# A graph network with experts on one core: the choice of nodes or-ed by operations of one tensor and a scalar

## The chip, the core and the metric

The kernel runs on one core of a Trainium2 chip. The metric is the device time of one execution in microseconds (us). The engines are PE (matrix products), DVE (vector), ACT (scalar), POOL (GpSimd) and SP (which issues DMAs). They work side by side and wait for one another by semaphores.

## The reference

The input is 1250 nodes of 768 numbers and 40000 edges. After a layer norm, three graph-attention layers of four heads each run over the same input, and their outputs are joined and projected; this is added to x. Then comes the part that the change touches, a layer of eight experts over the normed x2:

```python
logits = xf @ gate_weight.T                       # 1250 x 8
scores = softmax(logits, axis=-1).T
vals, idx = top_k(scores.reshape(-1), 2 * 1250)   # the 2500 best of all 10000 pairs
gate = zeros(8 * 1250).at[idx].add(vals).reshape(8, 1250)
h = gelu(einsum('sd,edh->esh', xf, w1) + b1)
y = einsum('es,esd->sd', gate, einsum('esh,ehd->esd', h, w2) + b2)
```

So of the 10000 pairs of node and expert the 2500 with the highest score are chosen, however they fall on the experts, ties by order.

## The kernel before, in words

The stages follow one another: counting the edges and the first encoding, turning the counts, projections, attention, the joined projection (`mix`), then `experts`. There each engine has its own program, written out in its order, and semaphores join them.

`experts` begins with the layer norm (`layernorm_turned`), the logits on PE, and the scores `sc`, 125 partitions x 80 numbers, on DVE. All 10000 scores are positive, so their float32 bit patterns order as whole numbers do. The choice of nodes finds the pattern of the 2500th score, `least`, three bits at a time from the top, in PLACES = 10 rounds on DVE (L1735 to L1745). Each round has these steps, each behind the one before by a semaphore (`step`):

- L1736: `cand`, seven candidates, is `least` or-ed with the seven digits of this place, a row of the table `digits_i`. `least` is one int32 number per partition, read again and again for all seven.
- L1739: for each of the seven, DVE compares the 80 scores of each partition with the candidate and sums what reaches it into `count`. The last of them releases PE.
- L1932 (PE): a product with a matrix of ones adds `count` over the partitions, in `ex_ps`.
- L1743: the number of candidates that at least 2500 scores reach is the digit.
- L1744: the digit times the place gives `bit`.
- L1745: `least` is or-ed with `bit`.

Then come one more count (L1747), five rounds of the same kind for ties in float32 (L1753 to L1763: `cand2` at L1755, the counts at L1757), the gates (L1767), the lists of nodes for each expert (L1782 to L1831), and `seated`, the semaphore at L1831 on which POOL waits before it gathers the first nodes. After it the tiles of 128 chosen nodes go through the experts' two products.

Beside the choice POOL has other work. It runs `split_low` for the first two experts, L1500 for w1 and L1502 for w2: the low part of the weights is the weight less its rounded part, a subtraction of two tensors in SBUF of 128 x 2304 numbers. Each waits for ACT's rounded part (L1642, L1646), and ACT for the load. The second expert's loads are issued by SP (L1509, L1512) when POOL has done with the first expert's, and the third expert's when it has done with the second's. DVE makes the low parts of the later experts, from the tiles of the second expert on.

Near the start of the kernel (L371) POOL makes such low parts too, of 128 x 768 numbers, in `count_and_encode`, beside operations of DVE on 80 x 40 numbers (L546 to L550):

```python
step(dve.tensor_scalar(hit[:, 0, :], buck[:, :], float(BD - 1), minmax[:, 0:1], ALU.add, ALU.is_ge))
step(dve.tensor_scalar(hit[:, 1, :], buck[:, :], minmax[:, 1:2], None, ALU.is_le))
```

Of the kernel before, what the change touches and what calls it, by code (L numbers as in the profile page):

```python
# [4 lines left out]
ALU = mybir.AluOpType  # L5
# [11 lines left out]
P = 125  # L17
# [1312 lines left out]
DIGITS = 7  # L1330
# [11 lines left out]
def experts(nc, sem, ident, y, stats, gw_dram, w1_dram, b1_dram, w2_dram, b2_dram, out_dram, xn_dram):  # L1342

    with ExitStack() as ctx:
# [73 lines left out]
        digits_i = sb("ex_digits_i", [P, PLACES, DIGITS], I32)  # L1418
# [11 lines left out]
        least = sb("ex_least", [P, 1], I32)  # L1430
        cand = sb("ex_cand", [P, DIGITS], I32)
        bit = sb("ex_bit", [P, 1], I32)
# [71 lines left out]
        with nc.Block() as block:  # L1504
# [192 lines left out]
            def _(dve):  # L1697
# [13 lines left out]
                def step(ins):  # L1711
                    n[0] += 1
                    ins.then_inc(dstep, 1)
                    dve.wait_ge(dstep, n[0])
# [18 lines left out]


                for i in range(PLACES):  # L1735
                    step(dve.tensor_tensor(cand[:, :], least[:, :].broadcast_to([P, DIGITS]), digits_i[:, i, :],  # L1736
                                           ALU.bitwise_or))
                    for j in range(DIGITS):
                        last = dve.tensor_scalar(reached[:, j, :, :], sc[:, :, :], cand[:, j:j + 1].bitcast(F32), None,  # L1739
                                                 ALU.is_ge, ALU.add, accum_out=count[:, j:j + 1])  # L1740
                    last.then_inc(counted, 1)
                    dve.wait_ge(summed, i + 1)
                    step(dve.tensor_scalar(hits[:, :], sums, float(TAKEN), None, ALU.is_ge, ALU.add, accum_out=digit[:, :]))  # L1743
                    step(dve.tensor_scalar(bit[:, :], digit[:, :], digits_f[:, i, 0:1], None, ALU.mult))  # L1744
                    step(dve.tensor_tensor(least[:, :], least[:, :], bit[:, :], ALU.bitwise_or))  # L1745

                dve.tensor_scalar(reached[:, 0, :, :], sc[:, :, :], least[:, :].bitcast(F32), None, ALU.is_gt, ALU.add,  # L1747
                                  accum_out=count[:, 0:1]).then_inc(counted, 1)
# [344 lines left out]
```

## Time and profile before

| | |
|---|---|
| median of 3 runs | 1657.08 us (1656.92 to 1659.21) |
| profiled execution, its own time | 1659.66 us |
| its span, first to last instruction | 1657.6 us |
| around the span | 2.06 us |
| busy: PE, PE's weight loads, DVE, ACT, POOL | 82%, 73%, 67%, 28%, 11% of the span |
| mean granted clock of PE | 0.884 of full speed |

A row of a timeline gives the start and the length of an instruction in us, then engine, line of the kernel, operation, what it writes and reads, and its shape. Behind it stands in brackets how long the engine had been idle, where it had. Time that an instruction spends held up after it has begun counts as busy. The page lists instructions by the program's names: `ex_least<-ex_least,ex_bit` writes `ex_least` from both.

### The profile page before, as it was taken

To read this page: it belongs to the slowest core of one execution; us is meant where nothing else is said; L and a number is where in the kernel's file an instruction comes from. 1 tells how busy PE (TensorE), PEld (TensorE's weight loads), DVE (VectorE), ACT (ScalarE), POOL (GpSimd) and SP (SyncE) were. 2 spreads that over 40 slices of the span, in tenths; PEclk is the share of its full clock that TensorE was granted. 3 is DMA by queue.
4 is the path that set the end of the run, shared out by engine and by line. 5 is a ranking of instruction groups with operands and counts; after the bars stand their busy time and mean duration, and the time that the engine had idled before them with its cause. 6 is when DMAs were issued, how large, how long until landed. Compare 5 with 4: busy or idle time off the path is not lost. (4 is left out here: it accounts for less than half of the span.)

```text
span 1657.6 us, 22127 instructions
## 1 busy us (share of the span) xinstructions
PE 1361.1 (82%) x7252; PEld 1206.8 (73%) x7253; DVE 1107.2 (67%) x2084; ACT 466.3 (28%) x836; POOL 177.5 (11%) x288
## 2 busy tenths in 40 slices
PE   1878998779999799999999968999955156888875
PEld 1335665349999799999989967999953144878765
DVE  6787777459999699989989934333325785444542
ACT  2011111131221255554545514222112100333321
POOL 3000001110000000000000000000002201344443
PEclk9976999769999999999999987999976555999988
DMA  7001222655447368412332227211032213345531
GB/s 205 8 23 45 86 90 68 176 142 141 145 123 217 86 152 214 100 54 77 94 82 83 76 67 220 68 53 52 24 96 79 91 34 89 131 152 168 185 118 62
DMA packets 82491, 173.01 MB, mean 104 GB/s; under 512 B 16270, under 2 KB 45194, under 8 KB 80906
## 3 DMA queue, kind: packets, MB, share of 16 engines
q1 hardware_dynamic: 56274, 112.21, 23.3%
q10 hardware_dynamic: 20132, 36.64, 8.2%
q0 software_dynamic: 6000, 23.05, 4.3%
q8 instruction: 50, 0.82, 0.2%
q14 instruction: 35, 0.29, 0.1%
HBM read 128.32 MB, written 49.99 MB: 108 GB/s over the span
## 5 line engine op out<-in xcount | busy, mean ns | idle before, releaser
L1155 PE MATMUL at_acc<-at_h,at_q 125*125 125x193 f32 x2400 | 395.6, 329 | 14.3 <-DVE at_q L1104 10.4
L1155 PEld LDWEIGHTS at_acc<-at_h,at_q 125*125 125x125 f32 x2400 | 395.0, 189 | 14.9 <-issue 10.7
L1038 ACT ACTIVATE at_e<-at_e,src_score 125x1250 f32<-125x1250 f32 x120 | 160.6, 1340 | 154.6 <-DVE at_e L1092 154.4
L1104 DVE SCALAR_TENSOR_TENSOR at_q<-at_e,at_cntt 125x1250 f32<-125x1250 f32 x120 | 175.0, 1459 | 7.9 <-ACT at_e L1038 7.9
L409 PE MATMUL ps_c<-b1h,a1h 125*128 x476 | 148.8, 456 | 33.1 <-DVE b1h L593 28.5
L898 DVE CUSTOM_DVE_ANT_0 pj_junk<-as_bc,far 125x1250 bf16<-125x1250 f32 x120 | 167.0, 1459 | 9.8 <-PEq L698 9.4
L409 PEld LDWEIGHTS ps_c<-b1h,a1h 125*128 x476 | 53.5, 117 | 113.3 <-issue 91.1
L1092 DVE SCALAR_TENSOR_TENSOR at_e<-at_d_first,src_score 125x1250 f32<-125x1250 f32 x60 | 90.9, 1518 | 14.1 <-PEq L787 14.1
L593 DVE TENSOR_TENSOR b1h<-cols_q,col_t 125x1252 f16 x119 | 96.0, 807 | 0.0
L1092 DVE SCALAR_TENSOR_TENSOR at_e<-at_d_second,src_score 125x1250 f32<-125x1250 f32 x60 | 91.1, 1518 | 0.0
L1531 POOL MEMSET ex_xt_hi<- 128x24 f32 x1 | 0.1, 118 | 847.6 <-POOLq L1202 847.6
L591 DVE TENSOR_TENSOR a1h<-cells_q,near_t 125x512 f16 x119 | 54.3, 457 | 53.1 <-PE ps_c L409 48.4
L1268 DVE TENSOR_TENSOR mx_y<-mx_acc,mx_bout 125x768 f32<-125x768 f32 x10 | 9.6, 958 | 120.1 <-PE mx_acc L1313 120.1
L1313 PE MATMUL mx_acc<-mx_w_first,mx_emb_hi 128*125 128x384 f32 x400 | 88.3, 343 | 1.1 <-DVE mx_y L1268 1.1
L1235 ACT ACTIVATE mx_r<-mx_tp,mx_bias 128x125 f32<-128x125 f32 x180 | 47.1, 419 | 125.8 <-PE mx_tp L1299 125.8
L1313 PEld LDWEIGHTS mx_acc<-mx_w_first,mx_emb_hi 128*125 128x125 f32 x400 | 71.5, 188 | 1.4 <-issue 1.4
L1853 DVE SCALAR_TENSOR_TENSOR ex_yo<-ln_turn,ex_gates,ex_yg 128x768 f32<-128x768 f32 x24 | 24.4, 1017 | 69.5 <-DMA ex_yg<-out_dram,ex_iy 45.5
L1313 PE MATMUL mx_acc<-mx_w_rest,mx_emb_hi 128*125 128x384 f32 x320 | 69.6, 339 | 0.0
L507 ACT ACTIVATE cnt_sb<-ps_c 128x313 f32<-128x313 f32 x40 | 17.3, 433 | 183.6 <-PEq L414 183.6
L936 PE MATMUL pj_hp<-enc_w_hi,x_hi 128*125 128x384 f32 x240 | 62.6, 342 | 5.8 <-PEq L918 5.8
L135 PE MATMUL ln_turn<-ident,ln_xn 125*128 125x125 f32 x120 | 28.5, 421 | 43.4 <-DVE ln_xn L127 43.4
L1652 ACT ACTIVATE ex_xg_hi<-ex_ps 128x384 fp32r<-128x384 f32 x50 | 21.8, 489 | 148.8 <-PE ex_ps L1975 148.8
(299 smaller groups left out, 2513.5 us busy)
## 6 DMA issues: line engine op xcount, KB each, us to landing
ex_w<-in_w_dram SPq DMA_DIRECT2D x16, 1152.0 KB, 6.9
h_dram<-pj_ht ACTq DMA_DIRECT2D x30, 337.8 KB
agg_dram<-at_agg SPq DMA_DIRECT2D x12, 840.0 KB
mx_a_in<-agg_dram ACTq DMA_DIRECT2D x30, 336.0 KB
enc_w<-in_W_dram SPq DMA_DIRECT2D x24, 384.0 KB, 3.7
at_h<-h_dram ACTq DMA_DIRECT2D x2, 3377.5 KB
as_bc<-as_dram SPq DMA_DIRECT2D x12, 546.9 KB
at_d_first<-dd_dram SPq DMA_DIRECT2D x6, 1093.8 KB
```

The lines of the kernel that those rows point to most:

```text
L135: last = pe.transpose(turn[:, k, c // 3, (c % 3) * P:(c % 3 + 1) * P], xn[:, k, c * 128:(c + 1) * 128], ident[0:P, 0:P])
L409: last = pe.matmul(ps_c[:, k, 0:SW], a1h[:, bass.ds(n % 2, 1), :, q].rearrange("p o c -> p (o c)"), b1h[:, bass.ds(n % 2, 1), :, q].rearra ...
L591: dve.tensor_tensor(a1h[:, bass.ds(m % 2, 1), :, :].rearrange("p o c q -> p (o c) q"), cells_q[:, :, :], near_t[:, k, bass.ds(g, 1), :].br ...
L593: dve.tensor_tensor(b1h[:, bass.ds(m % 2, 1), :, :].rearrange("p o c q -> p (o c) q"), cols_q[:, :, :], col_t[:, bass.ds(g, 1), :].broadca ...
L898: dve.tensor_tensor_reduce(out=junk[:, j % 2, :], in0=as_bc[:, h % 2, :], in1=far[:, j, :], scale=1.0, scalar=-3e38, op0=ALU.add, op1=ALU.max,
L936: last = pe.matmul(hp[:, t % 2, k, 0:2 * C], x_part[:, c, ts], w_part[:, c, k * 2 * C:(k + 1) * 2 * C], start=(c == 0 and x_part is x1_hi ...
L1038: act.activation(e[:, T % EB, :], e[:, T % EB, :], ACT.Exp, bias=src_score2[:, l, i, h:h + 1]).then_inc(e_made, 1)
L1092: dve.scalar_tensor_tensor(out=e[:, T % EB, :], in0=d_bc[n % 2][:, 0, :], scalar=src_score[:, l, i, h:h + 1], in1=d_bc[n % 2][:, 1, :], op ...
L1104: dve.scalar_tensor_tensor(out=q[:, T % QB, :], in0=e[:, T % EB, :], scalar=1.0, in1=cntt[:, i, :], op0=ALU.min, op1=ALU.mult).then_inc(q_ ...
L1155: last = pe.matmul(acc[:, bank(n, b), o * CH:(o + 1) * CH], q[:, T % QB, j * P:(j + 1) * P], h_sb[:, (l * NT + i) * H + h, :], start=(i == ...
L1235: last = act.activation(r[:, a + c, :], tp[:, n, c * P:(c + 1) * P], ACT.Relu, bias=bias[:, a + c:a + c + 1])
L1313: last = pe.matmul(acc[:, o, 0:384], e_part[:, k, c, 0:P], weights(part, c)[:, o * 384:(o + 1) * 384], start=(c == 0 and e_part is emb_hi ...
```

## The change

Two lines of each of the ten rounds are written in another form. Before, both or-operations take two tensors (`tensor_tensor`); `least` is spread over the seven columns by a step of zero. After, they take one tensor and a scalar per partition (`tensor_scalar`), and the scalar is `least`, one int32 number per partition.

```diff
                 for i in range(PLACES):
-                    step(dve.tensor_tensor(cand[:, :], least[:, :].broadcast_to([P, DIGITS]), digits_i[:, i, :],
-                                           ALU.bitwise_or))
+                    step(dve.tensor_scalar(cand[:, :], digits_i[:, i, :], least[:, :], None, ALU.bitwise_or))
...
-                    step(dve.tensor_tensor(least[:, :], least[:, :], bit[:, :], ALU.bitwise_or))
+                    step(dve.tensor_scalar(least[:, :], bit[:, :], least[:, :], None, ALU.bitwise_or))
```

Lines, order, semaphores and tiles stay otherwise as they are.

## Rows read from the trace of the kernel before

**Rows 1.** Stretches: window, length, busy us (instructions) by engine, granted clock, DMA share, GB/s.

```profile
1270.00:1298.50 28.50, 2.92 (x16) 2.65 (x16) 23.44 (x66) 10.63 (x9) 20.08 (x4) 0.54 0.38 124
```

**Rows 2.** Chain that ended last, in order of time: start us, us, what.

```profile
1280.23 4.98 DVE ex_cand L1736
```

**Rows 3.** Groups by line and shape, DVE, from 1215 us on.

```profile
L1736 DVE TENSOR_TENSOR ex_cand<-ex_least,ex_digits_i 125x7 int32<-125x7 int32 x10 | 11.3, 1132 | 0.3
...
L1745 DVE TENSOR_TENSOR ex_least<-ex_least,ex_bit 125x1 int32<-125x1 int32 x10 | 5.8, 575 | 0.3
```

**Rows 4.** Single lines: count, min/median/max ns, first and last start, shape.

```profile
L1736 DVE TENSOR_TENSOR ex_cand<-ex_least,ex_digits_i x10: 166/167/5018, 1274.9 to 1317.5; 125x7 int32<-125x7 int32 x10
...
L1745 DVE TENSOR_TENSOR ex_least<-ex_least,ex_bit x10: 159/160/2325, 1277.9 to 1320.5; 125x1 int32<-125x1 int32 x10
...
L1739 DVE TENSOR_SCALAR_CACHE_REDUCE ex_reached<-ex_sc,ex_cand x70: 287/292/297, 1275.1 to 1319.0; 125x80 bf16<-125x80 f32 x70
...
L1744 DVE TENSOR_SCALAR ex_bit<-ex_digit,ex_digits_f x10: 214/214/214, 1277.6 to 1320.2; 125x1 int32<-125x1 f32 x10
...
L1755 DVE TENSOR_SCALAR ex_cand<-ex_digits_f,ex_least x5: 230/230/231, 1322.0 to 1334.5; 125x7 f32<-125x7 f32 x5
```

**Rows 5.** Timeline of POOL, 1270 to 1300 us.

```profile
1275.13 5.05 POOL L1500 TENSOR_TENSOR ex_w_lo<-ex_w,ex_w_hi 128x2304 fp32r<-128x2304 f32 x1 [50.04 <-ACT ex_w_hi L1642]
1280.14 5.04 POOL L1502 TENSOR_TENSOR ex_w_lo<-ex_w,ex_w_hi 128x2304 fp32r<-128x2304 f32 x1
1288.19 5.04 POOL L1500 TENSOR_TENSOR ex_w_lo<-ex_w,ex_w_hi 128x2304 fp32r<-128x2304 f32 x1 [3.01 <-ACT ex_w_hi L1642]
1293.20 5.03 POOL L1502 TENSOR_TENSOR ex_w_lo<-ex_w,ex_w_hi 128x2304 fp32r<-128x2304 f32 x1
```

**Rows 6.** Timeline of DVE, 1268 to 1300 us.

```profile
1274.87 0.17 DVE L1736 TENSOR_TENSOR ex_cand<-ex_least,ex_digits_i 125x7 int32<-125x7 int32 x1
...
1277.63 0.21 DVE L1744 TENSOR_SCALAR ex_bit<-ex_digit,ex_digits_f 125x1 int32<-125x1 f32 x1
1277.87 2.33 DVE L1745 TENSOR_TENSOR ex_least<-ex_least,ex_bit 125x1 int32<-125x1 int32 x1
1280.23 4.97 DVE L1736 TENSOR_TENSOR ex_cand<-ex_least,ex_digits_i 125x7 int32<-125x7 int32 x1
...
1288.24 5.02 DVE L1736 TENSOR_TENSOR ex_cand<-ex_least,ex_digits_i 125x7 int32<-125x7 int32 x1
...
1295.85 0.21 DVE L1744 TENSOR_SCALAR ex_bit<-ex_digit,ex_digits_f 125x1 int32<-125x1 f32 x1
1296.09 2.15 DVE L1745 TENSOR_TENSOR ex_least<-ex_least,ex_bit 125x1 int32<-125x1 int32 x1
1298.28 0.17 DVE L1736 TENSOR_TENSOR ex_cand<-ex_least,ex_digits_i 125x7 int32<-125x7 int32 x1
```

**Rows 7.** Timeline of DVE, then of POOL, in the first 13 us.

```profile
7.61 1.28 DVE L546 TENSOR_SCALAR hit<-buck,minmax 80x40 f32<-80x40 f32 x1
8.93 1.73 DVE L547 TENSOR_SCALAR hit<-buck,minmax 80x40 f32<-80x40 f32 x1
...
10.93 0.24 DVE L549 TENSOR_SCALAR cand<-hit,gran 80x40 f32<-80x40 f32 x1
11.08 1.78 DVE L550 TENSOR_SCALAR cand<-hit,gran 80x40 f32<-80x40 f32 x1
...
7.01 3.61 POOL L371 TENSOR_TENSOR enc_w_lo<-enc_w,enc_w_hi  x2 [0.33 <-issue]
10.99 1.84 POOL L371 TENSOR_TENSOR enc_w_lo<-enc_w,enc_w_hi  x1 [0.37 <-ACT enc_w_hi L483]
```

**Rows 8.** Timeline of POOL, ACT and SP's queue around the choice.

```profile
1392.11 0.74 POOL L1602 MEMSET ex_xg<- 128x768 f32 x1 [93.89 <-DVE ex_idx L1831]
...
1285.98 2.12 ACT L1642 ACTIVATE ex_w_hi<-ex_w 128x2304 fp32r<-128x2304 f32 x1 [8.93 <-DMA ex_w<-in_w_dram]
...
1280.27 0.39 SPq L1509 DMA_DIRECT2D ex_w<-in_w_dram  x1
```

## The prediction

> **What bounds the kernel now.** I began with the page's chain of waits and its fifth part, since DVE is only 67% busy over the whole. In the stretch that chooses the nodes DVE is busy for 23.4 of 28.5 us [rows 1], and the chain of waits runs through DVE alone there, with one piece of 4.98 us on an operation over 7 numbers [rows 2]. The groups by line and shape say how odd that is: the ten `cand` operations (L1736) average 1132 ns, the ten `least` operations (L1745) 575 ns [rows 3]. Their medians are 167 and 160 ns [rows 4], and a round that nothing disturbs lasts 3.20 us: from the `cand` at 1298.28 [rows 6] to the last one at 1317.5 [rows 4] there are six. So 11.32 - 10 x 0.167 = 9.65 us and 5.75 - 10 x 0.160 = 4.15 us are something else: 13.8 us in all.
>
> The timeline shows what. POOL runs four subtractions of 5.04 us, each with two inputs in SBUF (the low parts of the first two experts' weights): 1275.13 to 1280.18, then at once to 1285.18, and 1288.19 to 1293.23, then at once to 1298.23 [rows 5]. Four of DVE's or-operations are long, and each ends 0.02 to 0.03 us after one of POOL's: `least` at 1277.87 ends at 1280.20, `cand` at 1280.23 ends at 1285.20, `cand` at 1288.24 ends at 1293.26, `least` at 1296.09 ends at 1298.24 [rows 6]. DVE waits inside the instruction until POOL's is done, which the idle column doesn't show. What lies between keeps its time under POOL: the counting operations of L1739 take 287 to 297 ns in all seventy, and L1744, a tensor and scalars with one number per partition, takes 214 ns in all ten [rows 4], of which those at 1277.63 and 1295.85 run under POOL [rows 6].
>
> **The change part by part.** Nothing moves between engines; no DMA, semaphore or queue entry is added, and SP's and POOL's order stays. Twenty DVE instructions change form.
>
> *Their own price.* I take it from the nearest rows of the new form. For `least`, one number per partition, L1744 at 214 ns in place of 160: +0.055 us. For `cand`, 7 numbers, L1755 at 230 ns [rows 4] in place of 167: +0.063 us. Ten of each on the chain: +1.2 us. Neither row is a bitwise operation on int32; the old form costs here what float operations of its form do, so I keep the rows, with 0 (the new form as cheap as the old) and twice that, +2.4 us, as bounds.
>
> *The waits of `least`.* L1744 has the new shape, 1 number per partition from SBUF to SBUF, and ran unhindered under POOL twice. So `least` stops waiting: 2.17 + 1.99 = 4.15 us go from these places.
>
> *The waits of `cand`.* Here the change can fail. In the kernel's first microseconds three operations of just this form (a tensor of 40 numbers per partition and a scalar per partition, SBUF to SBUF) met POOL's subtractions, and all three waited: L546 took 1282 ns and L547 1733 ns, ending at 8.89 and 10.66, where POOL's two of 1.8 us end at about 8.8 and 10.62; L550 took 1782 ns and ended at 12.86, POOL at 12.83; L549, the same form without POOL ahead of it, took 240 ns [rows 7]. One second tensor fewer doesn't free an operation of 40 numbers. The question is whether 7 behave as 40 or as 1. From 1 to 7 numbers the new form gains 16 ns, where the old one gains 7 for the same step; from 7 to 40, by contrast, only 10 ns for 33 numbers [rows 4, 7]. So something besides the count changes between 1 and 7, and 7 and 40 lie on one gentle line. The rows are of different operations, so this is a hint and no proof; I take 7 as 40: `cand` still waits. That nothing waits is the other bound.
>
> The Trainium skill speaks against the change in the same way: SBUF — State Buffer, "Who interferes with whom", says that `tensor_scalar` in a two-port mode locks the port pair that GpSimd uses, and VectorE: DVE Perf Modes, "Mode 2×_2P", lets an odd count qualify when source and destination have the same one. By that rule `cand`, 7 to 7, waits and the sum is the one below; without it the sum is that of rival 1. No row of this trace shows a count of 7 under POOL in the new form.
>
> *Laid along POOL's four intervals.* From the end of one `cand` to the start of the next there are 3.04 us now (1285.20 to 1288.24 [rows 6]), 3.09 with the dearer `least`. The first `cand` starts at 1274.87, before POOL. The second is issued at 1274.87 + 3.32 = 1278.19 and waits to 1280.20. The third is issued at 1283.29 and waits to 1285.20. The fourth, at 1288.29, meets POOL's third operation, begun at 1288.19, and waits to 1293.26. The fifth, at 1296.35, waits to 1298.25. Now the fourth `cand` ends at 1298.28 + 0.17 = 1298.45 [rows 6]. So one round more is done by then: 3.20 + 0.20 us gained. After it five `cand` and six `least` pay their extra: 5 x 0.063 + 6 x 0.055 = 0.65 us. The sum is -3.40 + 0.65 = **-2.8 us**. Of the 4.15 us of waits taken from `least`, most comes back at the `cand` behind it, since POOL is still busy.
>
> *What follows.* All behind the choice hangs on this DVE chain: POOL sat idle 93.9 us until DVE released it at 1392 [rows 8]. The one thing there that doesn't move, the weights of the third expert, is loaded behind POOL's third and fourth operations, from 1293.23 on [rows 5]; it is needed only in the tiles of the second expert, over 90 us later. I charge nothing for it; if that cover were gone, the wait would be that load's, of the 5.7 us that the second expert's first load took to reach ACT (1280.27 to 1285.98 [rows 8]). PE is at the lower clock of 1.2 GHz here (0.54 granted [rows 1]), with small products only, and stays so; nothing is charged.
>
> The profiled execution took 1659.66 us, 2.06 us more than its span of 1657.6, and is 2.6 us above the median of 1657.08. The difference of 2.8 us holds against either: 1654.8 for the span, 1656.9 for that execution, and 1654.3 for the median.
>
> **Rivals.**
> 1. *Seven numbers slip through like one.* All 13.8 us go and 1.2 are paid: -12.6 us, 1644.5. For it: L1744. Against: L546, L547, L550 and the 16 ns step. Chance 0.22.
> 2. *The fourth `cand` wins its race.* It is issued only 0.10 us after POOL's third operation starts, whose start hangs on a load and ACT's copy [rows 5, 8]. If POOL is over 0.10 us later, `cand` goes first, a round is done under POOL, and by the last release six `cand` are done, not five: another 3.32 us less 0.25 for POOL's later end, in all -5.8 us, 1651.3. Against: POOL's place came out as it stands in the one execution seen, and the first release adds the dearer `cand` on DVE's side. Chance 0.15.
> 3. *Slower: DVE misses the seams.* If the new form needs more of the port than the old one and POOL's next operation takes it first, the second `cand` waits from 1278.19 to 1285.20 and the third from 1288.29 to 1298.25. Then only three `cand` are done where four are now: +3.20 - 0.20, and the extra of seven `cand` and eight `least`, +0.88: +3.9 us, 1661.0. It decides as soon as one seam, at 1280.18 or 1293.23, is missed. Against: L546 got in at the seam at 8.8 in the new form. Chance 0.06.
> 4. *The change doesn't do what it says*, say because the scalar's int32 pattern is converted before the or; then another number of nodes passes and the tiles behind it change. Without it, some late wait could also swallow the 2.8 us. No row prices the first; for the second the time is 1657. Together 0.05.
>
> **How the numbers follow.** The forecast has 0.52: 1654.3 us, its own bounds 1653.1 (the or-operations as cheap as now, 0.65 us less, and 0.5 of scatter) to 1655.5. A difference of 0.2%, 3.3 us, is about what a measurement of this kernel can tell from none. The forecast's 0.17% lies inside, but near: I give a fifth of its chance, 0.10, to faster. Faster: 0.10 + 0.22 + 0.15 = 0.47. Slower: 0.06, and 0.02 of case 4: 0.08. Same: 0.45. The range goes down to rival 1 with its cheaper bound, 1644.5 - 1.2 = 1643.3, and up to 1657.5, past the forecast and the swallowed gain; rival 3 is left out.
>
> **What would show it.** In the changed kernel's timeline `least` at about 214 ns in all ten, and four `cand` long, of about 2.0, 1.9, 5.0 and 1.9 us, each ending with a POOL subtraction; the fifth `cand` ends near 1298.25 and L1747 starts near 1317.9, not 1320.67. All `cand` near 230 ns would make the prediction wrong by rival 1; three long ones and an earlier last round, by rival 2; a `cand` of 7 us or more, by rival 3; a `least` that is long, by the step that takes L1744 for it.

## The result and the profile after

| | before | after |
|---|---|---|
| median | 1658.79 us (17 runs, 1656.81 to 1664.06) | 1654.21 us (17 runs, 1649.32 to 1658.44) |
| ratio, 95% interval | | 0.9978 (0.9970 to 0.9985) |
| profiled execution's span | 1657.6 us | 1652.2 us |

The changed kernel is 0.22% faster, 3.6 us of 1658.79 (2.5 to 5.0 by the interval). The forecast was 2.8 us, 0.17%, and a median of 1654.3. That the median came out 0.1 us beside it is luck: the median before had moved from 1657.08 to 1658.79 with more runs, and the medians lie 4.6 us apart where 2.8 were worked out; the two offsets cancel.

The timeline of DVE answers [rows 6]. Shown are the first `cand`, the first `least`, the four long `cand` and the one after them (`least` now stands on L1744):

```profile
1272.89 0.23 DVE L1736 TENSOR_SCALAR ex_cand<-ex_digits_i,ex_least 125x7 int32<-125x7 int32 x1
...
1275.96 0.21 DVE L1744 TENSOR_SCALAR ex_least<-ex_bit,ex_least 125x1 int32<-125x1 int32 x1
1276.21 2.02 DVE L1736 TENSOR_SCALAR ex_cand<-ex_digits_i,ex_least 125x7 int32<-125x7 int32 x1
...
1281.31 1.92 DVE L1736 TENSOR_SCALAR ex_cand<-ex_digits_i,ex_least 125x7 int32<-125x7 int32 x1
...
1286.32 5.03 DVE L1736 TENSOR_SCALAR ex_cand<-ex_digits_i,ex_least 125x7 int32<-125x7 int32 x1
...
1294.44 1.90 DVE L1736 TENSOR_SCALAR ex_cand<-ex_digits_i,ex_least 125x7 int32<-125x7 int32 x1
...
1299.42 0.23 DVE L1736 TENSOR_SCALAR ex_cand<-ex_digits_i,ex_least 125x7 int32<-125x7 int32 x1
```

The timeline of POOL in the same execution answers [rows 5]:

```profile
1273.15 5.05 POOL L1500 TENSOR_TENSOR ex_w_lo<-ex_w,ex_w_hi 128x2304 fp32r<-128x2304 f32 x1 [49.41 <-ACT ex_w_hi L1642]
1278.16 5.04 POOL L1502 TENSOR_TENSOR ex_w_lo<-ex_w,ex_w_hi 128x2304 fp32r<-128x2304 f32 x1
1286.27 5.04 POOL L1500 TENSOR_TENSOR ex_w_lo<-ex_w,ex_w_hi 128x2304 fp32r<-128x2304 f32 x1 [3.08 <-ACT ex_w_hi L1642]
1291.28 5.03 POOL L1502 TENSOR_TENSOR ex_w_lo<-ex_w,ex_w_hi 128x2304 fp32r<-128x2304 f32 x1
```

Each long `cand` ends with one of POOL's subtractions: 1276.21 + 2.02 = 1278.23 against the next one's start at 1278.16, 1283.23, 1291.35 and 1296.34. The prediction had them at 2.0, 1.9, 5.0 and 1.9 us; they are 2.02, 1.92, 5.03 and 1.90. No `least` is long any more. The groups by line and shape answer [rows 3] (busy us, mean ns), and the single lines [rows 4] (count, min/median/max ns):

```profile
L1736 DVE TENSOR_SCALAR ex_cand<-ex_digits_i,ex_least 125x7 int32<-125x7 int32 x10 | 12.2, 1224 | 0.4
...
L1744 DVE TENSOR_SCALAR ex_least<-ex_bit,ex_least 125x1 int32<-125x1 int32 x10 | 2.1, 214 | 0.3
```

```profile
L1736 DVE TENSOR_SCALAR ex_cand<-ex_digits_i,ex_least x10: 229/230/5028, 1272.9 to 1312.7; 125x7 int32<-125x7 int32 x10
...
L1744 DVE TENSOR_SCALAR ex_least<-ex_bit,ex_least x10: 212/214/214, 1276.0 to 1315.8; 125x1 int32<-125x1 int32 x10
```

`least` has lost all that it waited, 5.8 to 2.1 us in sum. `cand` has not: its sum went up, from 11.3 to 12.2 us. The waits, as the sums less ten medians, were 13.8 us in all and are now 12.24 - 10 x 0.230 = 9.9 us, all of them on `cand`.

Place by place, with the undisturbed length taken off, the two waits of `least` (2.17 and 1.99 us) have moved to the `cand` behind it and are little shorter there (1.79 and 1.67). One `cand` waits 4.8 us as before. The gain sits at the remaining one. Before, `least` used the moment between POOL's first two subtractions, and the `cand` right behind it waited through the whole second one, 4.80 us. Now `cand` uses that moment itself, the rest of its round runs beside POOL's second subtraction, and only the next `cand` waits, for 1.69 us. So the waits fell by 3.9 us and the forms cost 1.2 us more.

Where the 5.4 us between the two profiled executions went is read off marks in the timelines. I call **the stage** the stretch from the first `cand` to the count behind the ten rounds (L1747 before, L1746 now). The count before, the count after, and POOL's release after, from the timelines (the release before is in [rows 8]):

```profile
1320.67 0.30 DVE L1747 TENSOR_SCALAR_CACHE_REDUCE ex_reached<-ex_sc,ex_least 125x80 bf16<-125x80 f32 x1
...
1316.00 0.30 DVE L1746 TENSOR_SCALAR_CACHE_REDUCE ex_reached<-ex_sc,ex_least 125x80 bf16<-125x80 f32 x1
...
1387.46 0.74 POOL L1602 MEMSET ex_xg<- 128x768 f32 x1 [91.16 <-DVE ex_idx L1830]
```

The stage lasts 1316.00 - 1272.89 = 43.11 us, against 1320.67 - 1274.87 = 45.80 before, so 2.69 us less; 2.8 was the sum. From the count to POOL's release it is 71.5 us (71.4 before). The tail from that release to the end is 264.7 us against 265.5 [rows 8], 0.8 us less, and the first `cand` came 2.0 us earlier. In these last two parts nothing was changed, and they differ by as much among executions of one kernel: four executions of the changed kernel have their first `cand` at 1272.89, 1274.47, 1274.93 and 1274.26, and tails of 264.7, 264.1, 265.6 and 264.0 us. So the span alone shows about twice what the change does; the stage is the better ruler, and all experiments below are read by it, from the start of the first `cand` to the start of the count.

### The profile page after: what moved, and what is told of

It is laid out like the page before. It is cut to its first block and busy times, and to the rows that moved or that the text cites. A ratio compares the mean times of both kernels' runs of the same rounds, so it can differ in the third digit from the quotient of the medians.

```text
span 1652.2 us, 22127 instructions
## 1 busy us (share of the span) xinstructions
PE 1362.9 (82%) x7252; PEld 1209.4 (73%) x7253; DVE 1104.1 (67%) x2084; ACT 466.5 (28%) x836; POOL 180.4 (11%) x288
```

## The experiments

The theory: a DVE instruction is held, from its start to the end of POOL's subtraction, when it needs the second way into SBUF that DVE shares with POOL. Two tensors in SBUF need it; so does one tensor and a scalar in the form of `cand`, if there is more than one number per partition. Why a single number escapes is not shown by any run. Nor is it the count of numbers alone: the counting operations of L1739 also take a tensor, of 80 numbers, and a scalar per partition, but sum as well, and none of seventy is held [rows 4]. The theory leaves them out. The rivals lay the waits to the bitwise form, to the place in the program or to something else in `cand`.

**Half the change: `least` alone.**

```diff
-                    step(dve.tensor_tensor(least[:, :], least[:, :], bit[:, :], ALU.bitwise_or))
+                    step(dve.tensor_scalar(least[:, :], bit[:, :], least[:, :], None, ALU.bitwise_or))
```

> Only the or of least takes a scalar; cand is or-ed by two tensors as before. Theory: least, one number, never waits; cand with two tensors in SBUF waits at the same four places as the new form (about 2.1, 1.9, 5.0, 1.9 us), so all of the gain stays and cand's dearer form is saved: stage 45.80 - 3.40 + 6 x 0.055 = 42.7 us, total 3.1 us under before. Rival (both forms are needed, or the gain comes from cand): stage near 45.8 us.

The timeline of DVE in this kernel, the first `cand`, the long ors and the count:

```profile
1274.56 0.17 DVE L1736 TENSOR_TENSOR ex_cand<-ex_least,ex_digits_i 125x7 int32<-125x7 int32 x1
...
1277.81 2.08 DVE L1736 TENSOR_TENSOR ex_cand<-ex_least,ex_digits_i 125x7 int32<-125x7 int32 x1
...
1282.99 1.90 DVE L1736 TENSOR_TENSOR ex_cand<-ex_least,ex_digits_i 125x7 int32<-125x7 int32 x1
...
1287.98 4.86 DVE L1736 TENSOR_TENSOR ex_cand<-ex_least,ex_digits_i 125x7 int32<-125x7 int32 x1
...
1295.92 1.91 DVE L1736 TENSOR_TENSOR ex_cand<-ex_least,ex_digits_i 125x7 int32<-125x7 int32 x1
...
1317.18 0.30 DVE L1747 TENSOR_SCALAR_CACHE_REDUCE ex_reached<-ex_sc,ex_least 125x80 bf16<-125x80 f32 x1
```

The stage lasts 1317.18 - 1274.56 = 42.62 us, and the ratio to before is 0.9976 (0.9961 to 0.9991). `cand` with two tensors waits at the same four places and about as long (4.86 for 5.03 us, as POOL's third subtraction had begun 0.21 us ahead of it and not 0.05). By the stage, all of the gain of the change lies in the one line for `least`, and 0.5 us more; the ratios of the two kernels can't be told apart.

**Half the change: `cand` alone.**

```diff
-                    step(dve.tensor_tensor(cand[:, :], least[:, :].broadcast_to([P, DIGITS]), digits_i[:, i, :],
-                                           ALU.bitwise_or))
+                    step(dve.tensor_scalar(cand[:, :], digits_i[:, i, :], least[:, :], None, ALU.bitwise_or))
```

> Only the or of cand takes a scalar; least is or-ed by two tensors as before. The stage is read from the first cand to the count behind the ten rounds: 45.8 us before, 43.1 us with both changed. Theory (a DVE instruction waits for POOL's subtraction when it needs the second SBUF read path: two tensors in SBUF, or one tensor of more than one number taken in the two-port way): least waits at the first release as before (about 2.3 us), cand behind it waits 5 us, cand of the next round 5 us, least of the round after 2.1 us, as before, and seven later cand cost 0.063 us each: stage 46.2 us, total the same as before or 0.4 us more. Rival (the gain of the change comes from cand's new form, which waits less than the old one): stage near 43 us.

The timeline of DVE in this kernel, the first `cand`, the long ors and the count:

```profile
1272.85 0.23 DVE L1736 TENSOR_SCALAR ex_cand<-ex_digits_i,ex_least 125x7 int32<-125x7 int32 x1
...
1275.91 2.26 DVE L1744 TENSOR_TENSOR ex_least<-ex_least,ex_bit 125x1 int32<-125x1 int32 x1
1278.21 4.97 DVE L1736 TENSOR_SCALAR ex_cand<-ex_digits_i,ex_least 125x7 int32<-125x7 int32 x1
...
1286.21 5.10 DVE L1736 TENSOR_SCALAR ex_cand<-ex_digits_i,ex_least 125x7 int32<-125x7 int32 x1
...
1294.15 2.15 DVE L1744 TENSOR_TENSOR ex_least<-ex_least,ex_bit 125x1 int32<-125x1 int32 x1
...
1319.17 0.30 DVE L1746 TENSOR_SCALAR_CACHE_REDUCE ex_reached<-ex_sc,ex_least 125x80 bf16<-125x80 f32 x1
```

The same four as in [rows 6], in their old places: `least`, `cand`, `cand`, `least`. The stage lasts 1319.17 - 1272.85 = 46.32 us, and the ratio is 0.9998 (0.9988 to 1.0009). By the stage, the new form of `cand` gained nothing and cost its 0.5 us; the ratio is too wide to show so little.

**The same form, its tensor in PSUM.** The table of digits lies in a part of PSUM that is free during the choice; nothing else differs from the changed kernel.

```diff
-        digits_i = sb("ex_digits_i", [P, PLACES, DIGITS], I32)
...
         f2 = ln["turn"]
+        digits_i = f2[0:P, 1, 1, 0:PLACES * DIGITS].rearrange("p (i j) -> p i j", j=DIGITS).bitcast(I32)
```

> As the changed kernel, but the table of digits lies in PSUM, so cand reads its tensor from PSUM and only its scalar from SBUF. Theory (the wait is for the second SBUF read path): a PSUM source takes no second path, no cand and no least waits, ten rounds of 3.32 us: stage 33.2 us, total 9.9 us under the changed kernel and 12.6 us under before (ratio 0.992). Rival (the wait belongs to the written tile in SBUF, to the bitwise form on int32 or to the semaphore before it): the four long cand stay, stage 43 us.

The single line of `cand` in this kernel, and from the timeline the first `cand` and the count:

```profile
L1736 DVE TENSOR_SCALAR ex_cand<-ln_turn,ex_least x10: 224/225/226, 1274.9 to 1304.8; 125x7 int32<-125x7 int32 x10
...
1274.95 0.23 DVE L1736 TENSOR_SCALAR ex_cand<-ln_turn,ex_least 125x7 int32<-125x7 int32 x1
...
1308.08 0.30 DVE L1746 TENSOR_SCALAR_CACHE_REDUCE ex_reached<-ex_sc,ex_least 125x80 bf16<-125x80 f32 x1
```

Ten of 224 to 226 ns and none long, though POOL's four subtractions of 5.03 to 5.06 us lie beside the choice as before, from 1275.20 to 1298.51. The stage lasts 1308.08 - 1274.95 = 33.13 us and the ratio is 0.9921 (0.9904 to 0.9939). So neither the form nor the int32 nor the written tile is enough to make `cand` wait; its tensor in SBUF is what it takes. This is also what rival 1 of the prediction would have looked like, and its 12.6 us (0.76%) were sized right.

**The same form, one number at a time.** This tells a count of 7 from a count of 1, with everything in SBUF.

```diff
-                    step(dve.tensor_scalar(cand[:, :], digits_i[:, i, :], least[:, :], None, ALU.bitwise_or))
+                    for j in range(DIGITS):
+                        last = dve.tensor_scalar(cand[:, j:j + 1], digits_i[:, i, j:j + 1], least[:, :], None, ALU.bitwise_or)
+                    step(last)
```

> As the changed kernel, but cand is made by seven or-operations of one number each. Theory (a single number per partition does not take the two-port way): none waits. Six more instructions per round, each started 0.07 to 0.13 us behind the one before: 4 to 8 us more over ten rounds; stage 33.2 + 4 to 8 = 37 to 41 us, total 1 to 8 us under before. Rival (a tensor-and-scalar or of cand waits whatever its count, for its place in the program): waits of some 10 us stay on top, stage 47 to 51 us.

The single line of `cand` in this kernel, and from the timeline the first seven and the count:

```profile
L1737 DVE TENSOR_SCALAR ex_cand<-ex_digits_i,ex_least x70: 201/205/215, 1275.7 to 1312.6; 125x1 int32<-125x1 int32 x70
...
1275.65 0.94 DVE L1737 TENSOR_SCALAR ex_cand<-ex_digits_i,ex_least 125x1 int32<-125x1 int32 x7
...
1315.92 0.30 DVE L1748 TENSOR_SCALAR_CACHE_REDUCE ex_reached<-ex_sc,ex_least 125x80 bf16<-125x80 f32 x1
```

None of seventy is long. The seven of a round take 0.94 us together in place of 0.23, and the stage lasts 1315.92 - 1275.65 = 40.27 us: 7.1 us of extra instructions are paid, and still it is 2.8 us shorter than with one `cand` of seven that waits. The ratio is 0.9949 (0.9933 to 0.9964). The stage came out inside the 37 to 41 us expected. The total did not: the ratio says 8.5 us under before (6.0 to 11.1) where 1 to 8 were expected and the stage has 5.5. The profiled execution, 1654.6 us, was the slowest of the four; what the others gained beyond the stage, no run here shows.

**Two tensors, one of them in PSUM.** The kernel before with its old forms; the digits and `bit` lie in PSUM.

```diff
-        digits_i = sb("ex_digits_i", [P, PLACES, DIGITS], I32)
-        bit = sb("ex_bit", [P, 1], I32)
...
         f2 = ln["turn"]
+        digits_i = f2[0:P, 1, 1, 0:PLACES * DIGITS].rearrange("p (i j) -> p i j", j=DIGITS).bitcast(I32)
+        bit = f2[0:P, 1, 1, 80:81].bitcast(I32)
```

> The kernel before with its two-tensor or-operations, but the digits and the bit lie in PSUM, so each or has one tensor in SBUF and one in PSUM. Theory (only a second tensor from SBUF takes the shared path): no or waits, cand 0.167 and least 0.160 us: stage 32.0 us, total 13.8 us under before (ratio 0.9917), 1.2 us under the kernel with the digits in PSUM and two scalar forms. Rival (any operation of two tensors uses the second path, wherever the second lies): four long ors stay as before, stage 45.8 us.

The single lines of `cand` and `least` in this kernel, and from the timeline the first `cand` and the count:

```profile
L1736 DVE TENSOR_TENSOR ex_cand<-ex_least,ln_turn x10: 160/161/162, 1278.2 to 1307.0; 125x7 int32<-125x7 int32 x10
...
L1745 DVE TENSOR_TENSOR ex_least<-ex_least,ln_turn x10: 155/155/156, 1281.2 to 1310.0; 125x1 int32<-125x1 int32 x10
...
1278.16 0.16 DVE L1736 TENSOR_TENSOR ex_cand<-ex_least,ln_turn 125x7 int32<-125x7 int32 x1
...
1310.16 0.30 DVE L1747 TENSOR_SCALAR_CACHE_REDUCE ex_reached<-ex_sc,ex_least 125x80 bf16<-125x80 f32 x1
```

Operations of two tensors, and nothing waits. The stage lasts 1310.16 - 1278.16 = 32.00 us, what ten undisturbed rounds take. The ratio is 0.9907 (0.9885 to 0.9928): 0.93% or 15 us less than before, 1643.2 us in the median, the fastest version of this study and one that needs no new form at all.

**The race at POOL's third subtraction.** A POOL memset of 128 x 256 numbers stands ahead of it.

```diff
             eng.wait_ge(w1_hi_made, e + 1)
+            if e == 1:
+                eng.memset(pause[:, :], 0.0)
             eng.tensor_tensor(w1_lo[:, k, :, :], w1[:, :, :], f32(w1_hi[:, k, :, :]), ALU.subtract).then_inc(w1_lo_made, 1)
```

> As the changed kernel, with one POOL memset of 128 x 256 numbers, some 0.3 us, put between ACT's release and POOL's third subtraction, so that this one starts 0.3 us later. Theory (whichever asks first has the path for its whole instruction): the fourth cand is issued before POOL's third subtraction and takes 0.23 us; three cand are long, about 2.0, 1.9 and then 1.9 us, and a fourth of 1.9 us at the last release, none of 5 us; six cand are done by the last release. Stage 43.1 - 3.07 = 40.0 us, total 3 us under the changed kernel, 5.8 us under before (ratio 0.9965). Rival (POOL has priority, or the path is held from ACT's release on): the 5 us wait stays, stage 43 us or 0.3 more.

The timeline of DVE in this kernel, the first to the sixth `cand` and the count, and of POOL at the third subtraction:

```profile
1272.13 0.23 DVE L1739 TENSOR_SCALAR ex_cand<-ex_digits_i,ex_least 125x7 int32<-125x7 int32 x1
...
1275.44 2.02 DVE L1739 TENSOR_SCALAR ex_cand<-ex_digits_i,ex_least 125x7 int32<-125x7 int32 x1
...
1280.55 1.91 DVE L1739 TENSOR_SCALAR ex_cand<-ex_digits_i,ex_least 125x7 int32<-125x7 int32 x1
...
1285.55 0.23 DVE L1739 TENSOR_SCALAR ex_cand<-ex_digits_i,ex_least 125x7 int32<-125x7 int32 x1
...
1288.87 1.86 DVE L1739 TENSOR_SCALAR ex_cand<-ex_digits_i,ex_least 125x7 int32<-125x7 int32 x1
...
1293.81 1.91 DVE L1739 TENSOR_SCALAR ex_cand<-ex_digits_i,ex_least 125x7 int32<-125x7 int32 x1
...
1312.07 0.30 DVE L1749 TENSOR_SCALAR_CACHE_REDUCE ex_reached<-ex_sc,ex_least 125x80 bf16<-125x80 f32 x1
```

```profile
1285.33 0.31 POOL L1502 MEMSET ex_pause<- 128x256 f32 x1 [2.90 <-ACT ex_w_hi L1645]
1285.60 5.09 POOL L1503 TENSOR_TENSOR ex_w_lo<-ex_w,ex_w_hi 128x2304 fp32r<-128x2304 f32 x1
```

The fourth `cand` starts at 1285.55 and takes 0.23 us; the subtraction, at 1285.60, comes second, and its bar is 5.09 us long where the others have 5.03 to 5.05. The stage lasts 1312.07 - 1272.13 = 39.94 us, 3.2 us less than the changed kernel's, and the ratio is 0.9966 (0.9948 to 0.9983). A pause put into one engine makes the kernel faster, because `cand` no longer waits 5 us there.

The pause alone doesn't show a race against an idle POOL, since `cand` was issued while the memset, which reads nothing, still ran. The start of the kernel before shows that case [rows 7]: POOL had been idle for 0.37 us, L549 began 0.06 us ahead of its subtraction at 10.99, took 0.24 us and was not held, and L550 behind it waited. So being first is what counts, with a small offset that the last section gives. Where POOL is first, DVE waits to the end of POOL's instruction. Whether POOL waits in its turn where DVE is first is not clear: its bars are only 0.04 to 0.05 us longer.

Does the race turn by itself in the changed kernel? It was profiled three times more.

> The changed kernel once more, for the race of its fourth cand. Over the executions seen POOL's third subtraction starts 7.91 to 8.25 us after its second; the changed kernel's fourth cand is issued 8.16 us after it. Theory: where the distance is under 8.16 us, that cand is long (5.0 us) and the stage lasts 43.1 us; where it is over about 8.2 us, cand goes first, three of 1.9 to 2.0 us and a last one of 1.9 us are seen and the stage lasts 40.0 us. Rival (the third subtraction keeps its place in this kernel and the race never turns): 43.1 us in each.

> As the run before it: 43.1 us if POOL's third subtraction starts under 8.16 us after its second, 40.0 us if over about 8.2 us.

> As the two runs before it: 43.1 us if POOL's third subtraction starts under 8.16 us after its second, 40.0 us if over about 8.2 us.

POOL's third subtraction started 7.92, 8.08 and 8.13 us after its second, the fourth `cand` 8.15 or 8.16 us after it, and was long each time (4.85, 5.00 and 5.05 us). The stages are 42.93, 43.08 and 43.13 us. So in four of four profiled executions `cand` lost, twice with only 0.03 to 0.05 us between the two starts. The kernel with the digits in PSUM had the distance at 8.25 us; in such an execution of the changed kernel `cand` would start 0.09 us ahead, which should turn the race, but none was seen.

**POOL's subtractions behind the choice.** Two kernels, the old forms and the new, with one line more each:

```diff
+                pool.wait_ge(gate_made, 1)
                 for e in range(2):
                     split_low(pool, e, e)
```

> The kernel before, but POOL's four subtractions wait until the gates are made, behind the choice. Both theories of the waits: nothing disturbs the ten rounds; this gives the price of the forms alone. Stage 10 x 3.205 = 32.0 us, all cand at 0.167 and all least at 0.160 us. The subtractions then meet the operations of two tensors behind the choice; the theory has some of those wait, up to 5 us each; total between 14 us under before and 6 us over it.

> The changed kernel with the same delay of POOL's subtractions. Stage 10 x 3.32 = 33.2 us, all cand at 0.230 and all least at 0.214 us: 1.2 us longer than its twin with the old forms, which is what the forms cost where nothing waits. A rival has the new forms cost nothing between instructions (only their bars are longer): stage 32.0 us in both.

The stage lasts 1300.87 - 1268.88 = 31.99 us with the old forms and 1305.54 - 1272.37 = 33.17 with the new, and no or is long in either. The forms alone cost 1.18 us, as the sum had it (1.2). The totals were 1658.06 and 1663.08 us, one execution each, beside a median before of 1657.6: the waits came back behind the choice. With the old forms, the stretch from the count to POOL's release grew from 71.4 to 90.3 us, and the 18.8 us are what the four bars below have over the 0.17, 0.17, 0.24 and 0.17 us of the same lines in the kernel before. So delaying POOL's work is no gain. The timeline of DVE in the kernel with the old forms, its long instructions, and POOL's beside them:

```profile
1319.07 5.04 DVE L1772 CAST ex_node_f<-ex_node 125x10 f32<-125x10 int32 x1
...
1324.22 4.88 DVE L1774 SCALAR_TENSOR_TENSOR ex_node_hi<-ex_node_f,ex_node_lo 125x10 f32<-125x10 f32 x1
...
1332.00 5.04 DVE L1784 TENSOR_TENSOR ex_over<-ex_cum,ex_limits 125x80 f32<-125x80 f32 x1
...
1337.35 4.61 DVE L1787 CAST ex_grans<-ex_grans_f 125x8 int32<-125x8 f32 x1
```

```profile
1319.04 5.04 POOL L1500 TENSOR_TENSOR ex_w_lo<-ex_w,ex_w_hi 128x2304 fp32r<-128x2304 f32 x1 [99.41 <-DVE ex_gate L1768]
1324.05 5.03 POOL L1502 TENSOR_TENSOR ex_w_lo<-ex_w,ex_w_hi 128x2304 fp32r<-128x2304 f32 x1
1331.90 5.04 POOL L1500 TENSOR_TENSOR ex_w_lo<-ex_w,ex_w_hi 128x2304 fp32r<-128x2304 f32 x1 [2.83 <-ACT ex_w_hi L1643]
1336.91 5.03 POOL L1502 TENSOR_TENSOR ex_w_lo<-ex_w,ex_w_hi 128x2304 fp32r<-128x2304 f32 x1
```

A cast of 10 numbers, a cast of 8, an operation of two tensors and a scalar, and one of 80 numbers from two tensors are held 4.6 to 5.0 us each. None is bitwise, and the two casts have a single tensor, which the expectation, with its operations of two tensors, had not named.

| kernel | stage, us | long ors | ratio to before, 95% |
|---|---|---|---|
| before | 45.80 | 2 `cand`, 2 `least` | |
| changed | 43.11 | 4 `cand` | 0.9978 (0.9970 to 0.9985) |
| `least` alone | 42.62 | 4 `cand` | 0.9976 (0.9961 to 0.9991) |
| `cand` alone | 46.32 | 2 `cand`, 2 `least` | 0.9998 (0.9988 to 1.0009) |
| changed, seven of one number | 40.27 | none | 0.9949 (0.9933 to 0.9964) |
| changed, pause on POOL | 39.94 | 4 `cand` of 1.9 to 2.0 | 0.9966 (0.9948 to 0.9983) |
| changed, digits in PSUM | 33.13 | none | 0.9921 (0.9904 to 0.9939) |
| before, digits and bit in PSUM | 32.00 | none | 0.9907 (0.9885 to 0.9928) |

## Why the prediction held, and where it was off

- **The price of the forms**, +1.2 us from L1744 and L1755: the int32 ors took 214 and 230 ns, the float rows' own numbers, and the two late kernels put the sum at 1.18 us.
- **`least` stops waiting**: shown, in all ten, and with one number at a time seventy more.
- **`cand` still waits**: this was the choice on which the size hung, 2.8 or 12.6 us, and the row of 40 numbers was the right neighbour for 7. My second argument, the 16 ns step between 1 and 7 numbers, is weaker than it looked: seventy ors of one number took 201 to 215 ns, one operation at one count, so a step of 16 ns lies near what single rows of the same shape scatter. The experiments, not that step, settle it. The rule cited from the Trainium skill (SBUF — State Buffer, "Who interferes with whom"; an odd count equal on both sides from VectorE: DVE Perf Modes, "Mode 2×_2P") agrees with the runs: 7 waited from SBUF and not from PSUM.
- **The walk along POOL's intervals**: four waits forecast to 0.1 us, one round gained, 2.69 us of stage against 2.8. The mechanism behind the sum is the one seen: the waits of `least` come back at the `cand` behind it, and the gain is the round that runs before the third `cand` waits.
- **The race**, rival 2: the margin was taken as 0.10 us and was 0.05 in the first execution, 0.23, 0.07 and 0.03 in the others. What I had weighed at 0.15 did not occur in the four executions seen, but its price was right: forced by the pause, it gave 3.2 us (3.07 worked out).
- **Where the total came out**: the medians lie 4.6 us apart, the ratio says 3.6, the stage 2.7. The forecast lies inside the ratio's interval of 2.5 to 5.0 us. But I had taken 0.2% as about what can be told from no difference, and put the likeliest case inside it. The measured 0.22% is outside, and its interval, 0.15% to 0.30%, is well clear of zero: that limit was too coarse, and the 2.8 us alone would have been told too. What more than the stage's 2.7 us the ratio shows, if it is anything but scatter, no run here tells apart. Executions without a profile in which `cand` wins the race would do it, but no profile shows one.
- **Rival 3**, the missed seam: both seams, with a subtraction behind and one in front, let DVE in wherever an or waited there, with the old form and the new.
- **Rival 1**, nothing waits: 12.6 us was the right price, but it took PSUM, not the new form, to have it.

## What to carry to other kernels

When a tiny DVE instruction shows a bar of microseconds, lay POOL's timeline beside it: ends that agree to a few hundredths of a us are the sign, and the idle column is silent. Then ask how many numbers per partition it takes from SBUF and on how many ways: going from two tensors to a tensor and a scalar frees an operation of one number, not one of seven, while moving one small operand to PSUM freed both, in either form. And a wait taken away from one instruction under a long neighbour is mostly paid by the next that needs the same way: of the 4.15 us taken from `least`, 3.5 came back at the `cand` behind it. What is gained is the work that fits in between, here one round of 3.2 us.

## What the runs showed of the hardware beyond what was expected

- The order of asking is not quite that of the bars. In the kernel with `cand` alone a `cand` began at 1286.21, 0.03 us ahead of POOL's subtraction at 1286.24, and still took 5.10 us; in the one with the pause a `cand` 0.05 us ahead went through. L549, against the subtraction of L371 in the kernel's first microseconds, agrees: 0.06 us ahead it went through in the kernel before [rows 7] and in the one with `least` alone; 0.01 us behind, in the kernel with the digits in PSUM, it was held to the end, by these rows of the timelines of DVE and POOL:

```profile
10.95 1.83 DVE L549 TENSOR_SCALAR cand<-hit,gran 80x40 f32<-80x40 f32 x1
...
10.94 1.80 POOL L371 TENSOR_TENSOR enc_w_lo<-enc_w,enc_w_hi  x1 [0.29 <-ACT enc_w_hi L483]
```

- A PSUM operand made the small ors no dearer: 225 against 230 ns for `cand` in the new form, 161 against 167 for `cand` and 155 against 160 for `least` in the old. Only the operation that writes `bit` into PSUM rose, from 214 to 221 ns.
